# The final result stored by groups of 512 tokens instead of in one transfer

### Which function is being tuned?

```python
def _L1_ffn_ref(hidden_states, gate_weight, gate_up_weights, down_weights, shared_gate_up, shared_down):
    ...
    gu = jnp.einsum('th,efh->tef', x, gate_up_weights)
    act = jax.nn.silu(gu[..., :F]) * gu[..., F:]
    y = jnp.einsum('tef,te,ehf->th', act, combine, down_weights)
    ...
    return y.reshape(B, S, H)
x = x + jnp.tanh(g_xattn[0]) * _L0_xattn_ref(_layernorm(x, axis=-1), ctx_1024, ...)
x = x + jnp.tanh(g_ffn[0]) * _L0_ffn_ref(_layernorm(x, axis=-1), ...)
x = x + jnp.tanh(g_xattn[1]) * _L1_xattn_ref(_layernorm(x, axis=-1), ctx_1024, ...)
x = x + jnp.tanh(g_ffn[1]) * _L1_ffn_ref(_layernorm(x, axis=-1), ...)
return x
```

### What does the change do?

SyncE issues four transfers of 512 KB, one for each group, and each waits until `o_read` has counted the residuals of its group. The drain of VectorE and its semaphore `x_done` go. The last wait is for all four transfers.

```diff
@@ -442,9 +441,10 @@
             with sp.Fori(1, NG - 1) as i:
                 next_context(i)
-            sp.wait_ge(x_done, 1)
-            sp.dma_start(out_d, x[:]).then_inc(stored, 16)
-            sp.wait_ge(stored, 16)
+            for i in range(NG):
+                sp.wait_ge(o_read, 2 + 3 * NT + G * (i + 1))
+                sp.dma_start(out_d[:, G * i:G * (i + 1), :], x[:, G * i:G * (i + 1), :]).then_inc(stored, 16)
+            sp.wait_ge(stored, 16 * NG)
...
@@ -1219,7 +1219,6 @@
             with dve.Fori(0, NG - 1) as i:
                 mixture(i, False)
             mixture(NG - 1, True)
-            dve.drain().then_inc(x_done, 1)
```

More of the change, by code:

```diff
@@ L291, in flamingo @@
         o_read = sem("o_read")
-        x_done = sem("x_done")
         stored = sem("stored")
```

### What does the profiler show before the change?

One profiled execution on the slowest core, in us unless ns is written; L12 is line 12 of the kernel. 1 busy time (PEld: TensorE's weight loads), 2 busy tenths in 40 slices (PEclk: granted clock), 3 DMA queues, 4 the chain that ended last, 5 costly groups with the idle time before them and its releaser, 6 DMA issues.

```text
span 1335.2 us, 16322 instructions
## 1 busy us (share of the span) xinstructions
PE 1038.4 (78%) x5301; PEld 855.8 (64%) x5301; DVE 697.9 (52%) x1659; ACT 431.5 (32%) x793; POOL 278.2 (21%) x223
## 2 busy tenths in 40 slices
PE   5989979989766400776667368887989999999997
PEld 3867858778545300665556226564657989898996
DVE  6277586675758897222223477575675324232221
ACT  4565465554623100111111032324252232322221
POOL 0414214133000001788787110010100000000000
PEclk8999999999887655888787566757666999899899
DMA  7004000000001040788786540000000000000001
GB/s 266 3 0 137 1 1 1 0 1 1 1 0 40 24 126 11 170 173 180 166 186 120 144 164 1 2 0 0 0 0 0 1 1 0 0 0 0 0 0 64
DMA packets 58967, 66.36 MB, mean 50 GB/s; under 512 B 5037, under 2 KB 55719, under 8 KB 58151
## 3 DMA queue, kind: packets, MB, share of 16 engines
q1 hardware_dynamic: 45268, 46.48, 11.1%
q0 software_dynamic: 12288, 18.88, 8.1%
q10 hardware_dynamic: 1363, 0.37, 0.1%
HBM read 48.13 MB, written 17.56 MB: 49 GB/s over the span
## 4 chain that ended last, share of the span: by engine, by line
PE 54%; DVE 14%; issue 12%; DMA 6%; ACT 6%; POOL 6%; ACTq 0%; DVEq 0%; POOLq 0%; SPq 0%
PE bank L1959 12%; PE bank L1978 7%; DMA acc<-y,dst_now 5%; PE bank L1619 4%; PE bank L1664 4%; PE bank L1887 3%; PE bank L1845 3%; PE bank L1649 3%; POOL acc L489 2%; PE bank L1970 2%; POOL xg L479 2%; PE bank L1904 2%; POOL q_lo L468 2%; DVE cand L901 1%; PE bank L1804 1%
## 5 line engine op out<-in xcount | busy, mean ns | idle before, releaser
L1959 PE MATMUL bank<-gu_hi,xnT_split 128*128 128x352 f32 x640 | 158.7, 328 | 0.0
L468 POOL TENSOR_TENSOR q_lo<-soft,q_hi 128x512 fp32r<-128x512 f32 x64 | 93.2, 1456 | 236.8 <-ACT soft L1313 236.7
L1959 PEld LDWEIGHTS bank<-gu_hi,xnT_split 128*128 128x128 f32 x640 | 112.6, 190 | 1.0 <-issue 0.7
L479 POOL DMA_INDIRECT xg<-table,src_now x64 | 63.9, 999 | 216.5 <-DVE src_now L927 197.4
L489 POOL DMA_INDIRECT acc<-y,dst_now x64 | 102.3, 1599 | 26.7 <-issue 20.3
L1959 PE MATMUL bank<-gu_lo,xnT_split 128*128 128x352 f32 x320 | 103.8, 324 | 0.0
L1183 DVE SCALAR_TENSOR_TENSOR soft<-sg,combine_w,bank 128x176 f32<-128x176 f32 x160 | 56.4, 395 | 87.4 <-PE bank L1959 81.3
L1978 PE MATMUL bank<-dn,attnT 128*128 128x256 f32 x448 | 101.2, 384 | 0.0
L1978 PEld LDWEIGHTS bank<-dn,attnT 128*128 128x128 f32 x448 | 85.6, 194 | 11.2
L707 DVE COPY qT<-bank 128x512 f32<-128x512 f32 x64 | 44.2, 691 | 87.7 <-PE bank L1664 86.6
L1517 ACT ACTIVATE sg<-bank 128x352 f32<-128x352 f32 x80 | 37.1, 464 | 152.0 <-PE bank L1959 151.9
(11 more groups left out here) (256 smaller groups left out, 2140.1 us busy)
## 6 DMA issues: line engine op xcount, KB each, us to landing
w_gu<-in_L_ffn_w_gu SPq DMA_DIRECT2D x32, 352.0 KB
w_dn<-in_L_ffn_w_down SPq DMA_DIRECT2D x32, 176.0 KB
acc<-zeros SPq DMA_DIRECT2D x2, 2176.0 KB, 11.4
acc_rows<-acc SPq DMA_DIRECT2D x8, 512.0 KB, 4.9
gu<-in_L_gu SPq DMA_DIRECT2D x1, 3520.0 KB, 13.7
table<-xw SPq DMA_DIRECT2D x4, 640.0 KB
wo<-in_L_xattn_Wo SPq DMA_DIRECT2D x2, 1024.0 KB, 16.2
wq<-in_L_xattn_Wq SPq DMA_DIRECT2D x1, 2048.0 KB, 18.5
```

The source lines that it names most:

```text
L468: pool.tensor_tensor(q2_lo[:, h % 3, :], q2[h % 2], q2_hi[:, h % 3, :], ALU.subtract).then_inc(q2_split, 1)
L479: pool.indirect_dma_start(xg[:, q, e, :], None, table, bass.IndirectOffsetOnAxis(ap=src_now[:, q, e:e + 1], axis=0)).then_inc(xg_loaded[q] ...
L1959: mm = pe.matmul(b[:, 0:2 * F1], v[:, c, j * P:(j + 1) * P], w[:, c, p, o, :], start=(n == 0), stop=(n == len(terms) - 1))
```

### What were the times without the change?

| what | value |
|---|---|
| time, median of 3 runs | 1337.47 us (1336.98 to 1337.78) |
| time of the profiled execution | 1336.93 us |
| span in the profile | 1335.2 us |
| TensorE (matmul) busy | 1038.4 us, 78% |
| VectorE busy | 697.9 us, 52% |
| ScalarE busy | 431.5 us, 32% |
| mean granted TensorE clock | 0.835 of full speed |

### What happened to the run time?

Change in run time: -0.29%.

| | before | after |
|---|---|---|
| time, median of 17 runs each | 1336.39 us (1332.96 to 1339.15) | 1332.55 us (1328.35 to 1334.89) |
| time of the profiled execution | 1336.93 us | 1333.48 us |
| span in the profile | 1335.2 us | 1331.7 us |
| end of the last residual | 1327.14 us | 1328.34 us |
| from there to the end of the span (the tail) | 8.1 us | 3.4 us |

The ratio of the times is 0.9971, 95% interval 0.9961 to 0.9981: 3.9 us faster, 2.5 to 5.2 us by the interval. The single times of either kernel are spread over more than 6 us, wider than the gain.

The account below looks back on a forecast made before the run. The end was taken as bound by a serial tail, the 2048 KB store after the last residual. Landing 2.9 us instead of 7.5 removes 4.6 us, allowed as 4.4: 1337.5 - 4.4 = 1333.1 us, range 1332.0 to 1334.4.

Parts of the forecast that it names:

- The end is a serial tail: After the last residual only the 2048 KB store runs to the span's end, landing 7.5 us after issue, all on the path.
- A fixed 1.4 us and the rest by bytes; 2.9 us for 512 KB: Final store: 1.4 us fixed plus bytes at some 348 GB/s; 512 KB takes about 2.9 us, not 7.5, removing 4.6 us.
- The three early stores hide completely: During the last stage's mixtures the DMA bar is empty, so three quarters of the bytes go earlier at no cost.
- The drain is worth at most 0.09 us: Between last residual and store issue: removing VectorE's drain gains at most 0.09 us.
- The allowance for a longer latency: Final store: at the 4.9 us of 512 KB loads the gain would be 2.6 us; 4.4 us taken instead of 4.6.
- The start of the sum, 1337.5 us: Whole kernel before the change: 1337.5 us, from which the forecast subtracted the gain of 4.4 us.
- The rival, a lower clock of TensorE: Mixture slices: granted clock down a tenth in three adds 11 us to 100 us, to about 1344; chance of slower 0.02.

### Why was the prediction right?

The main cause of the measured outcome: after the last residual nothing remains but the store, and the change leaves 512 KB there instead of 2048 KB. The store lands 2.9 us after its issue instead of 7.5, and the tail from the last residual to the end of the span is 3.4 us instead of 8.1, 4.7 us less. The times say 3.9 us less (ratio 0.9971, interval 2.5 to 5.2 us).

- **The end is a serial tail.** Held. The issue follows the last residual within 0.1 us in both kernels, and nothing but the store runs from there on; the span ends 0.4 to 0.5 us after its landing.
- **A fixed 1.4 us and the rest by bytes; 2.9 us for 512 KB.** Held to a tenth of a microsecond. Both terms were read from the 7.5 us of 2048 KB in the kernel before; 512 KB then landed in 2.9 us, and, where the last group was cut further, 384 KB in 2.5 and 128 KB in 1.7. The slices that are full of data have 347 GB/s on average with 512 KB, and 358 and 328 with 128 KB. In the Trainium skill, "DMA: Bandwidth & Descriptors", section "Anatomy of one DMA — SWDGE (gpsimd) path", a transfer issued by GpSimd has the same form, a fixed part of about 2.0 us and bytes at 436 GB/s. These stores are issued by SyncE, and this trace has lower numbers for both, 1.4 us and about 348 GB/s.
- **The three early stores hide completely.** Held. With them left out altogether the last stage took 276.54 us, as with them, and the time was 1332.95 us against 1332.55.
- **The drain is worth at most 0.09 us.** Held within what can be read. Without it the issue follows the residual by 0.03 us instead of 0.09. With one store of 2048 KB and no drain the tail was 7.9 us instead of 8.1, and the time didn't move (ratio 1.0001, 0.9987 to 1.0015).
- **The allowance for a longer latency.** The forecast took 0.2 us off the computed gain of 4.6 us, since loads of 512 KB had landed in 4.9 us. Not needed: a lone store of 512 KB landed in 2.9 us. With four stores of 512 KB issued together at the end, the first landed in 3.0 us and the others in up to 5.5, so the long landings came with transfers that share the rate. That kernel was no faster than the one before (0.9999). The forecast took the loads to run two by two; in the trace of the kernel before the first four of the eight were issued one after another from 744.2 to 745.7 us and landed in 3.9 to 7.1 us, and the two pairs after them in medians of 4.5 and 4.4. An estimate from the terms above, 1.4 us and 1024 KB at 348 GB/s, gives 4.4 for a pair.
- **The start of the sum, 1337.5 us.** This was the step that missed, by little: it was a median of three runs within 0.8 us of each other, and 17 runs have a median of 1336.39 us and a spread of 6.2 us. The forecast of 1333.1 us came out 0.6 us high because a start 1.1 us too high met a gain half a microsecond too large against the times. That the two offsets have opposite signs is luck, though it mattered little: from a start of 1336.4 the same gain gives 1332.0, 0.6 us low. The tail says that the gain is 4.7 us; the times can't tell 4.4 from 3.9.
- **The rival, a lower clock of TensorE, about 11 us if it fell by a tenth for 100 us.** Not seen: granted 0.97 of 2.4 GHz from 1050 to 1300 us before and after the change and with the early stores left out, and 242.1 us of matmuls in each. The forecast had read 0.8 to 0.9 for this stage off the bars of the page, whose digits are tenths cut down, 9 standing for 90% or more; that reading was too low, and the sum did not use it.

What separates this from a mere splitting of the store is its timing. In the section "Rules for kernel authors" of that page of the Trainium skill, one rule wants many small transfers joined into one, another wants a transfer issued early behind compute. The second agrees with the runs here: four stores issued at the end cost 8.1 us of tail, and the same four, three of them issued early, 3.4. On the first they show little at these sizes: the same bytes joined into one store at the end cost 7.9 us.

### What carries over to other kernels?

Look at what runs between the last compute instruction and the end of the span: if it is one store, its bytes are all on the path. Store each part as it becomes final and keep the last part small: here 2048, 512 and 128 KB behind the last residual gave tails of 8.1, 3.4 and 2.2 us, and of the 1.7 us in which 128 KB landed about 1.3 are not the bytes (an estimate, with 0.4 us of data); smaller stores were not tried. For an effect smaller than the spread of runs, compare a stretch of the trace that holds nothing else, and not two spans.

### What did the runs show of the hardware?

Counted from the start of the issue, most of a small store's fixed time lies ahead of its first byte. With 512 KB it was 0.9 us from there to the first byte and 0.5 us from the last byte to landing. With 128 KB, the DMA view from 1328 to 1332 us, slices of 0.1 us, issue at 1329.5:

```profile
GB/s 0 0 0 0 0 0 0 0 0 0 0 0 0 0 0 0 0 0 0 0 0 0 0 20 276 358 328 267 62 0 0 0 0 0 0 0 0 0 0 0
```

Data flows from about 1330.4 to 1330.8, again 0.9 us after the issue, and 0.4 us are left to the landing at 1.7 us. The Trainium skill, "DMA: Bandwidth & Descriptors", section "Anatomy of one DMA — SWDGE (gpsimd) path", puts most of the fixed time after the last byte, on the path of GpSimd; on the path of SyncE this trace shows the larger part in front. The 0.9 us include SyncE's own record of the issue, 0.37 and 0.34 us long; from its end to the first byte it is 0.5 to 0.6 us, about as much as behind the last byte.

The same instructions don't end at the same time in each execution. The first residual of the last stage began between 1046.4 us (one store at the end) and 1052.4 us (128 KB left for the end):

```profile
1046.41 0.48 DVE L626 SCALAR_TENSOR_TENSOR x<-bank,gates,x 128x256 f32 x1 [5.21 <-PE bank L1976]
1052.41 0.48 DVE L627 SCALAR_TENSOR_TENSOR x<-bank,gates,x 128x256 f32 x1 [5.20 <-PE bank L1977]
```

The programs are alike up to there, and from that row to the last residual all six profiles have 276.5 to 276.6 us. Part of the spread is there early: the first residual of the whole kernel, before:

```profile
L627 DVE SCALAR_TENSOR_TENSOR x<-bank,gates,x x48: 473/483/484, 128.9 to 1326.7; 128x256 f32 x32, 128x256 f32<-128x256 f32 x16
```

and with 128 KB left for the end:

```profile
L627 DVE SCALAR_TENSOR_TENSOR x<-bank,gates,x x48: 474/483/485, 130.9 to 1329.0; 128x256 f32 x32, 128x256 f32<-128x256 f32 x16
```

That is 128.9 against 130.9 us. Another part arises between 745 and 1045 us, where the granted clock (third column from the right) was 0.71 in the two kernels that store all at the end without a drain, and 0.68 or 0.69 in the others. With one store at the end, and after the change:

```profile
745.00:1045.00 300.00, 241.41 (x928) 174.06 (x929) 193.87 (x451) 99.86 (x166) 16.17 (x16) 0.71 0.09 33
745.00:1045.00 300.00, 241.10 (x906) 173.09 (x907) 194.09 (x447) 99.55 (x169) 17.07 (x20) 0.69 0.10 33
```

From the first addition of the first layer's mixture to `x`, at 751 to 754 us, to the first residual of the last stage it took 295.5 and 294.8 us in those two, and 297.9 to 298.1 us in the other four. These are single executions, and the clock differs between executions of one program too: over the whole of the kernel with one store at the end it went from 0.832 to 0.842 in twelve executions. What sets it was not tried.
